# Reordering the start-up of a fused attention and LoRA-expert block: weight loads, splits, first chunks and statistics

**Profiler page.** How to read it: one execution, slowest core, us unless ns; L and a number is a source line. 1 busy time by engine, 2 the same in 40 slices (tenths; PEclk the granted TensorE clock), 3 DMA queues, 4 the chain that set the end, 5 groups by cost and what they waited for, 6 DMA issues and landing times.

```text
span 371.6 us, 6246 instructions
## 1 busy us (share of the span) xinstructions
PE 362.3 (97%) x2146; PEld 341.8 (92%) x2146; DVE 244.6 (66%) x722; ACT 170.0 (46%) x283; POOL 179.8 (48%) x114
## 2 busy tenths in 40 slices
PE   8999998999999999999999999999999999999996
PEld 7666887997999899999999989999999999999996
DVE  1389989899588747786576676766577765553401
ACT  1456986505824565434735258235664251044030
POOL 0029999048715863269513775058541781032510
PEclk9999999999999999999999999999999999999999
DMA  8999913315513370315504083131803110001102
GB/s 273 374 387 384 390 40 113 115 57 204 193 32 141 130 235 34 114 57 177 218 0 134 36 270 125 56 113 60 313 22 112 57 59 0 2 0 56 58 0 113
DMA packets 20866, 48.80 MB, mean 131 GB/s; under 512 B 2160, under 2 KB 6384, under 8 KB 20848
## 3 DMA queue, kind: packets, MB, share of 16 engines
q1 hardware_dynamic: 20528, 48.54, 36.8%
q10 hardware_dynamic: 320, 0.03, 0.1%
HBM read 40.18 MB, written 8.39 MB: 131 GB/s over the span
## 4 chain that ended last, share of the span: by engine, by line
PE 72%; POOL 9%; DVE 9%; issue 3%; DMA 2%; ACT 2%; SPq 1%; DVEq 0%; POOLq 0%; ACTq 0%
PE bank L1172 55%; PE bank L1182 8%; PE bank L1288 5%; POOL w_ext_lo L509 5%; PE bank L1258 3%; DMA x_first<-in_x 2%; DVE x L932 2%; DVE x_stats L938 2%; DVE x_stats L807 1%; POOL cd_lo L480 1%; POOL x_rstd L469 1%; POOL g_rstd L485 1%; POOL cs_lo L475 1%; POOL b_up_lo L532 1%; ACT y L624 1%
## 5 line engine op out<-in xcount | busy, mean ns | idle before, releaser
L1172 PE MATMUL bank<-w_ext_hi,xt_hi 128*128 128x384 f32 (+1 forms) x384 | 132.0, 344 | 0.9 <-POOL w_ext_lo L509 0.7
L1172 PE MATMUL bank<-w_ext_lo,xt_hi 128*128 128x384 f32 (+1 forms) x384 | 129.3, 337 | 0.0
L1172 PE MATMUL bank<-w_ext_hi,xt_lo 128*128 128x384 f32 (+1 forms) x384 | 129.2, 336 | 0.0
L1172 PEld LDWEIGHTS bank<-w_ext_hi,xt_hi 128*128 128x128 f32 x384 | 72.4, 188 | 2.2 <-POOL w_ext_lo L509 1.0
L1172 PEld LDWEIGHTS bank<-w_ext_hi,xt_lo 128*128 128x128 f32 x384 | 72.2, 188 | 0.3
L1172 PEld LDWEIGHTS bank<-w_ext_lo,xt_hi 128*128 128x128 f32 x384 | 72.1, 188 | 0.0
L503 POOL TENSOR_TENSOR fin<-fin,resid 128x1024 f32<-128x1024 f32 x15 | 36.0, 2398 | 33.0 <-ACT fin L650 19.8
L650 ACT ACTIVATE fin<-bank,fin_shift,fin_scale 128x384 f32<-128x384 f32 (+1 forms) x45 | 25.3, 632 | 40.0 <-PE bank L1288 25.8
L497 POOL TENSOR_TENSOR resid<-x,tf_bias 128x1024 f32<-128x1024 f32 x14 | 33.2, 2395 | 0.5
L624 ACT ACTIVATE y<-x,x_neg_mean 128x1024 f32<-128x1024 f32 x16 | 18.5, 1153 | 32.3 <-DVE x_var L945 31.6
L480 POOL TENSOR_TENSOR cd_lo<-cd_raw,cd_hi 128x1024 fp32r<-128x1024 f32 x10 | 23.8, 2400 | 18.8 <-ACT cd_hi L594 18.8
(11 more groups left out here) (140 smaller groups left out, 696.6 us busy)
## 6 DMA issues: line engine op xcount, KB each, us to landing
out<-fin SPq DMA_DIRECT2D x15, 512.0 KB, 2.8
cd_raw<-in_ctx_cols SPq DMA_DIRECT2D x14, 512.0 KB, 6.8
xd_raw<-in_x_cols SPq DMA_DIRECT2D x14, 512.0 KB, 7.6
cs_raw<-in_ctx SPq DMA_DIRECT2D x14, 512.0 KB, 4.7
x_w<-in_x SPq DMA_DIRECT2D x14, 512.0 KB, 3.3
w_ext_raw<-in_w_ext_t SPq DMA_DIRECT2D x4, 768.0 KB, 13.3
w_ext_raw<-in_w_ext_t SPq DMA_DIRECT2D x2, 784.0 KB, 11.6
cd_first<-in_ctx_cols SPq DMA_DIRECT2D x4, 256.0 KB, 4.6
```

What stands on the lines that cost most here:

```text
L1172: last = nc.tensor.matmul(dst, w_at(weights[a], k), m_at(moving[c], k), start=(k == 0 and (a, c) == PARTS[0]), stop=(k == steps - 1 and (a ...
```

**Starting point.**

| what | us |
|---|---|
| time, median of 3 runs (lowest to highest) | 373.28 (373.17 to 373.63) |
| the profiled execution's own time | 373.39 |
| its span in the trace | 371.6 |
| TensorE matmul busy | 362.3 (97%) |
| TensorE weight load busy | 341.8 (92%) |
| VectorE busy | 244.6 (66%) |
| GpSimd busy | 179.8 (48%) |
| ScalarE busy | 170.0 (46%) |

**Task.**

```python
def xattn(inp_q, inp_k, inp_v):                 # q = layernorm(x), k = v = ctx
    t = einsum('oc,bcd->bod', Wt, inp_v)
    p = einsum('oc,bcd->bod', Wp, inp_q)
    g = einsum('oc,bcd->bod', Wg, inp_k)
    att = sum(pg * gg, axis=-1, keepdims=True)  # per group of 32 rows
    y = einsum('goi,bgid->bgod', Wzg, att * tg)
    return groupnorm(y) * gn_w + gn_b + inp_v

def ffn(x):
    probs = softmax(x @ W_router.T)
    combine = top2(probs) / sum(top2(probs))
    h = einsum('nd,erd->ner', x, A_stack) * combine
    return x @ W_base.T + b_base + einsum('ner,eor->no', h, B_stack) * 2.0

x = x + tanh(g_xattn) * xattn(layernorm(x), ctx, ctx)
x = x + tanh(g_ffn) * ffn(layernorm(x))
```

**Patch.** The queue loads the first half of the large weight's chunk 0 ahead of batch 1's columns, and the first half of chunk 1 ahead of batch 1's `x`. ScalarE and GpSimd split that half before other work: `w_m` is copied after it, and its low part is made only after batch 1's group norm. VectorE makes batch 0's first input sum before `att_sum(0)`. TensorE makes `first_chunk(1, 1)` before `y(2)`, and `y(2)` whole before `weighted(2)`. In `ends`, `x_stat` and `x_scalars` of the next batch stand ahead of `hct_low(i - 1, 1)`.

```diff
@@ v_bank
-            at = bank[0 if is_batch(b, 0) else 1 if is_batch(b, 1) else 3]
+            at = bank[0 if is_batch(b, 0) else 1 if is_batch(b, 1, 2) else 3]
@@ sync
             sp.dma_start(w_p_raw[:, :, :], wp_t.rearrange("(t p) c -> p t c", p=P)).then_inc(wp_loaded, 16)
+            load_half(0, 0)
             load_cols(1, (0,))
...
             load_cols(1, (1,))
-            load_half(0, 0)
             for t in range(T):
                 load_ctx(1, t)
             load_half(0, 1)
+            load_half(1, 0)
             for t in range(T):
                 load_x(1, t)
-            for n in (1, 2):
-                for h in range(2):
-                    load_half(n, h)
+            load_half(1, 1)
+            load_half(2, 0)
+            load_half(2, 1)
@@ gpsimd
             rstd_x(0)
-            pool.wait_ge(wm_hi, 1)
-            nc.gpsimd.tensor_tensor(w_m[1][:, :, :], w_m_full[:, :, :], w_m[0][:, :, :].bitcast(F32),
-                                    ALU.subtract).then_inc(wm_ready, 1)
+            half_low(0, 0)
             rstd_group(0)
-            half_low(0, 0)
             half_low(0, 1)
-            half_low(1, 0, 2)
+            half_low(1, 0)
             rstd_x(1)
-            half_low(1, 0, 2, 2)
+            half_low(1, 1)
             rstd_x1(0)
-            half_low(1, 1)
             half_low(2, 0)
             half_low(2, 1)
...
             rstd_group(1)
+            pool.wait_ge(x1_ready, count(T, 1, T))
+            pool.wait_ge(wm_hi, 1)
+            nc.gpsimd.tensor_tensor(w_m[1][:, :, :], w_m_full[:, :, :], w_m[0][:, :, :].bitcast(F32),
+                                    ALU.subtract).then_inc(wm_ready, 1)
             pool.wait_ge(wp_hi, 1)
@@ scalar
             y_copy(0, 3)
+            half_high(0, 0)
             act.wait_ge(wm_copied, 1)
...
-            half_high(0, 0)
...
             x1_center(0, 0)
+            half_high(1, 0)
             xt_high(0, 0)
             xt_high(0, 1)
             x1_center(0, 1)
-            half_high(1, 0)
...
-                exps(i - 1, 0)
+                if not is_batch(i, 2):
+                    exps(i - 1, 0)
...
-            xt_high(1, 0)
-            xt_high(1, 1)
+            for q in range(NQ):
+                xt_high(1, q)
             finish(0, 1)
             scale_s(2, 0)
             scale_s(2, 1)
-            xt_high(1, 2)
-            xt_high(1, 3)
             sn_high(2, 0)
             sn_high(2, 1)
-            for n in range(PAIRS):
-                y_copy(2, n)
+            y_copy(2, 0)
+            y_copy(2, 1)
+            exps(1, 0)
+            y_copy(2, 2)
+            y_copy(2, 3)
@@ vector
             y_stat(0, 2)
+            sum_inputs(0, 0)
             dve.wait_ge(wg_loaded, 16)
             att_sum(0, 0)
             att_sum(0, 1)
...
             group_means(0)
-            sum_inputs(0, 0)
             group_var(0)
...
-            for t in range(T):
-                x_stat(2, t)
-                x_scalars(2, t)
-                sum_inputs(2, t)
-                ctx_low_early(2, t)
+            x_stat(2, 0)
+            x_scalars(2, 0)
+            sum_inputs(2, 0)
+            xt_low(1, 2)
+            xt_low(1, 3)
+            ctx_low_early(2, 0)
+            x_stat(2, 1)
+            x_scalars(2, 1)
+            sum_inputs(2, 1)
+            ctx_low_early(2, 1)
...
-            xt_low(1, 2)
-            xt_low(1, 3)
...
             y_stat(2, 1)
+            fin_scalars(1)
+            gate(1, 0)
+            y_stat(2, 2)
+            y_stat(2, 3)
             att_sum(2, 0)
             att_sum(2, 1)
-            y_stat(2, 2)
-            y_stat(2, 3)
             y_means(2)
...
             def ends(i, prepare):
-                fin_scalars(i - 1)
-                gate(i - 1, 0)
+                if not is_batch(i, 2):
+                    fin_scalars(i - 1)
+                    gate(i - 1, 0)
                 group_means(i)
...
                 new_residual(i)
+                if prepare:
+                    next_stats(i + 1)
                 hct_low(i - 1, 1)
                 if prepare:
                     next_inputs(i + 1)
@@ tensor, rest_chunks
+                    elif t == 0 and is_batch(b, 1) and n == 1:
+                        ffn_chunk(b, t, dst, n, range(0, KH))
+                        sum_means(b + 1)
+                        ffn_chunk(b, t, dst, n, range(KH, KD))
@@ tensor
             first_chunk(1, 0)
+            transposes(1, (2, 3))
             pe.wait_ge(banks_read, banks_read_by(0, 0))
             ctx_rows(2)
             next_gram(2)
-            transposes(1, (2, 3))
+            first_chunk(1, 1)
             pe.wait_ge(wm_ready, 1)
             y_pair(2, 0)
+            pe.wait_ge(sn_lo_ready, split_count(T, 2, T))
+            y_pair(2, 2)
             pe.wait_ge(wp_ready, 1)
             weighted(2)
-            y_pair(2, 2)
-            pe.wait_ge(att_part, count(T, 2, T))
-            first_chunk(1, 1)
-            sum_means(2)
             step_end(2)
```

More of the change, by code:

```diff
@@ L503, in add, with half_low @@
                 nc.gpsimd.tensor_tensor(fin[:, :], fin[:, :], resid[:, t, :], ALU.add).then_inc(added, 1)
-            def half_low(n, h, steps=KH, first=0):
+            def half_low(n, h):
                 pool.wait_ge(chunk_hi, 2 * n + h + 1)
                 hi, lo = w_ext[n]
-                for k in range(h * KH + first, h * KH + first + steps):
+                for k in range(h * KH, (h + 1) * KH):
                     nc.gpsimd.tensor_tensor(lo[:, k, :], w_ext_raw[n][:, k, :], hi[:, k, :].bitcast(F32),
@@ L1096, in _, with next_stats @@
             y_stat(2, 1)
+            fin_scalars(1)
+            gate(1, 0)
+            y_stat(2, 2)
+            y_stat(2, 3)
             att_sum(2, 0)
             att_sum(2, 1)
-            y_stat(2, 2)
-            y_stat(2, 3)
             y_means(2)
-            def next_inputs(b):
+            def next_stats(b):
                 for t in range(T):
@@ L1106, in next_inputs @@
                     x_scalars(b, t)
+            def next_inputs(b):
                 sum_inputs(b, 0)
```

**Forecast.** Only gaps in TensorE's stream from the start-up up to 127 us were taken to move the end. Gains of 3.2 less charges of 0.5 and 0.85 gave 1.85 us: 371.4 us, range 370.4 to 372.6.

**Effect.** New time over old: 1.0135, so slower.

| | before | after |
|---|---|---|
| time, median (lowest to highest), us | 373.23 (372.35 to 373.63) | 378.55 (376.33 to 380.24) |
| ratio to the kernel before, 95% interval | | 1.0135 (1.0103 to 1.0167) |
| profiled execution, time and span, us | 373.39, 371.6 | 378.42, 376.6 |
| TensorE matmul busy, us | 362.3 | 365.7 |

A forecast was written before the change was run, and what follows sets the result against it.

The forecast's parts named there:

- What bounds the kernel: From batch 3 on TensorE waits for nothing; only gaps left in its stream by the start-up up to 127 us count.
- The four waits close: TensorE gaps: large weight's low part 0.72, b_up's 1.02, ahead of y(2) 0.87, cs_lo 0.59; together 3.2 us gained.
- the reason given: The fourth gap, 0.59 us on cs_lo, closes because batch 3's statistics run before hct_lo.
- A charge of 0.5 us for VectorE's first input sum: Before att_sum(0): 1.29 us sum against 0.35 us free shifts batch 0's chain about 0.9 us; half returns, 0.5 charged.
- The strongest way to the other side: Batch 1's columns behind 784 KB, late means: some 2 us before 60 us; hct_lo 2 us more per looped step; 374.3 us.
- The second first chunk fills TensorE ahead of y(2): Batch 1's second first chunk fills TensorE while cs_lo(2) is made, closing the 0.87 us gap ahead of y(2).
- 0.8 to 0.9 us for batch 3's statistics ahead of hct_lo(1, 1): Charge: hct_lo(1,1) waits for both statistics, comes near 116.0 us, TensorE there near 115.1; 0.8 to 0.9 us lost.
- In the steps of the loop nothing is lost: In later steps about 3 us of slack hide the same move of statistics ahead of hct_lo.

The follow-up runs named there:

- the later part alone: Kernel before with only the part acting after 70 us (first_chunk(1, 1), y(2), weighted(2) order, matching VectorE and ScalarE orders): 375.54 us, ratio 1.0062.

**Why the prediction was wrong.**

The forecast was a gain of 1.85 us, and the kernel lost 5.3 us. The main cause is that TensorE stands 2.42 us for the group means of batch 0 (0.19 us before) and then runs about 7 us at half clock: a 2 KB load (`gn_wb`) lands late, and a sum of VectorE was put right behind it. With that load issued earlier the kernel took 374.65 us and not 378.55 us. The later reorders, alone on the kernel before, cost 2.2 us.

**What bounds the kernel: right.** The prediction said that only gaps in TensorE's stream ahead of 127 us could move the end. After the first product of batch 3 (y(3), at 132.23 us) the kernel runs without a new wait, and the 5.05 us by which y(3) starts late are the whole loss of the profiled execution (span 376.6 and 371.6 us).

**The four waits close: they did, and it did not help.** The waits of 0.72 us on the split of the large weight, 1.02 us on b_up, 0.87 us ahead of y(2) and 0.59 us on cs_lo(3) are all absent after. The first two are a true gain: TensorE's lag behind the kernel before shrinks from 3.9 to 2.3 us between 38 and 65 us, and GpSimd's split began at 23.04 us, where the prediction put it near 23. The last one fits the reason given: it is absent in the changed kernel and in all four variants of it that run batch 3's statistics ahead of hct_lo(1, 1), and 1.19 and 2.32 us long in the two variants that do not.

**A charge of 0.5 us for VectorE's first input sum, moved ahead of `att_sum(0)`: this is the step that failed, and the main cause of the result.** I took the sum as 1.29 us against 0.35 us of free time, so batch 0's means would shift by 0.9 us, and looked no further. They shifted by 2.0 us, and the clock fell behind them. The new load order also holds back a 2 KB load, `gn_wb`, which VectorE needs just ahead of that place. It lands at 22.36 us and not 21.4 us, and VectorE stands 1.53 us for it. The sum then starts at 23.20 us beside GpSimd's split and takes 1.94 us, and TensorE stands 2.42 us for batch 0's means. Behind that idle the granted clock goes from 2.4 to 1.2 GHz for about 7 us, and what took 5.73 us takes 8.96 us. With `gn_wb` alone moved to the head of these loads the kernel took 374.65 us, with the sum alone put back 375.38 us, against 378.55 us. So 3.9 of the 5.3 us hang on the arrival of 2 KB, and 3.2 us on the place of the sum: the two act together. With unused products in TensorE's idle ahead of the means the clock stayed full and the kernel took 376.67 us. The strongest way to the other side that I named had late columns of batch 1 and therefore late means, 374.3 us. The means were late; the columns were not (their first product starts at 22.49 us, before the change at 22.75 us), the small load beside them was.

**The second first chunk fills TensorE ahead of y(2): right about the wait, wrong about its price.** I counted the 0.87 us that it wins and not what it pushes back. `first_chunk(1, 1)` and y(2) now stand ahead of `weighted(2)`, and ScalarE makes `exps(1, 0)` amid the copies of y(2). This part alone, on the kernel before, took 375.54 us against 373.31 us, ratio 1.0062 (1.0042 to 1.0082), so its loss is shown. Its way is read from rows and no run isolates it: TensorE is 3.2 us late at first_chunk(1, 0), but ScalarE's copies of batch 3's operands are 5.6 us late (cd_hi at 102.20 us, before at 96.56 us). So GpSimd's split cd_lo comes to lie beside most of VectorE's split xd_lo, which takes 5.03 us where it took 3.13 us, and TensorE waits 1.93 us for hct_lo(1, 0) behind it. Batch 2's means are used at 104.33 us and not 100.73 us, hardly more than the 3.2 us that TensorE was late already. With xd_lo moved behind hct_lo(1, 0) the wait there fell to 0.29 us, but xd_lo then stood 2.37 us ahead of batch 2's new residual, and TensorE waited 2.32 us for cs_lo(3).

**0.8 to 0.9 us for batch 3's statistics ahead of hct_lo(1, 1): near in size, by some luck.** TensorE waits 0.75 us there in the changed kernel, but it comes there 5 us later than before, not earlier. In variants the same wait is 1.24 us (the sum put back), 1.12 us (the 2 KB load first and the later reorders undone), 0.45 us (the idle filled) and absent (the 2 KB load first alone, where the clock had just fallen). In the steps of the loop nothing is lost, as the prediction had it.

**Left out:** `w_m`'s split, moved out of GpSimd's early stretch, now runs at 73.5 us with w_p's behind it, beside an xd_lo of VectorE that takes 1.97 us where it took 1.21 us. With that the wait at first_chunk(1, 0) is 1.19 us, before 0.23 us. It is 1.1 to 1.2 us in the changed kernel and the four variants with the new early order and 0.2 us in the two variants without it; no run isolates w_m's split. Three VectorE operations here are slow while GpSimd works beside them (1.94 for 1.29, 1.97 for 1.21, 5.03 for 2.37 us). The Trainium skill, SBUF — State Buffer, section "SBUF: two separate sides", says that a VectorE operation with two inputs in SBUF and a GpSimd operation that reads SBUF exclude each other for a whole instruction. These rows agree: GpSimd's four early split operations take 4.93 us with the sum beside them and 3.93 us where the sum was put back.

Even with `gn_wb` loaded first and the later reorders undone the kernel only drew level (ratio 1.0011, 0.9979 to 1.0042). Its trace has no wait on the split any more, but 4.8 us of waits of 0.5 to 1.1 us each at other places, where the kernel before had 4.0 us with those on the split among them. Which part of the new early order makes each of them was not tried.

**What to carry to other kernels.**

When loads change places on a queue, list every load behind the moved ones, the smallest too, with its landing and its first use; here the one with the least slack, 0.5 us between landing and use, set the price, and it was the smallest. A wait ahead of a busy TensorE can cost more than its length, because the clock may fall behind it: here 2.42 us of idle cost another 3.2 us. And a gap filled by pulling later work forward is only won if what is pushed back has slack over the whole chain to its last user, and does not come to lie beside another engine's work that slows it: here a loss of 2.2 us for a gap of 0.87 us.

**What was unexpected about the hardware.**

Idle of 2.42 us on TensorE was followed by a granted clock of 0.50 for about 7 us; shorter ones had mixed outcomes. Behind 1.93 us the clock fell in one execution (0.51 at 110 to 112 us) and stayed full in four others with that wait (1.91 to 1.93 us); behind 1.41 us it stayed full. In the run of the later part alone it fell behind two waits that the kernel before has too, of 0.72 and 1.02 us at 59 and 61 us:

```profile
60.00:62.00 2.00, 1.09 (x6) 0.77 (x5) 1.96 (x3) 1.97 (x4) 2.00 (x1) 1.00 0.01 2
62.00:64.00 2.00, 1.89 (x7) 1.89 (x8) 1.38 (x3) 1.60 (x3) 2.00 (x3) 0.56 0.00 0
64.00:66.00 2.00, 2.00 (x9) 2.00 (x8) 2.00 (x2) 0.92 (x2) 0.94 (x1) 0.59 0.00 0
```

In the traces of the kernel before and of the variant with xd_lo behind hct_lo the clock stays full behind the same two. So the clock can fall behind a wait in one execution and not in another, which fits the changed kernel's wide spread (376.33 to 380.24 us, where the kernel before had 372.35 to 373.63 us beside it): three of its executions, with a mean granted clock of 0.991, took 378.42, 379.67 and 380.24 us, and three with 0.995 took 376.33, 377.20 and 378.67 us. The Trainium skill, TensorE: Matmul & The Clock Gate, section "What's actually happening", names two levels of the clock gate, 1.2 and 2.4 GHz, and none between; the rows agree, since 0.79, 0.64 or 0.56 stand only where a stretch holds both.
